# Cross-attention kernel: the preparation's bias sum moved to PSUM and GpSimd, its loads put on two queues

### What is the reference?

```python
def _attention(x, src, dist, bias, Wq, Wk, Wv, Wo, Wth, bth, Wto, bto):
    q = jnp.einsum('bfd,dnh->bfnh', x, Wq) * H ** (-0.5)
    k = jnp.einsum('btd,dnh->btnh', src, Wk)
    v = jnp.einsum('btd,dnh->btnh', src, Wv)
    hbias = jax.nn.relu(dist[..., None] @ Wth + bth)
    qs_bias = (hbias @ Wto + bto)[..., 0]
    logits = jnp.einsum('btnh,bfnh->bnft', k, q)
    logits = logits + bias + qs_bias[:, None]
    w = jax.nn.softmax(logits, axis=-1)
    out = jnp.einsum('bnft,btnh->bfnh', w, v)
    return jnp.einsum('bfnh,nhd->bfd', out, Wo)
...
for i in range(L):
    y = _attention(_norm(x), encoder_outputs, decoder_encoder_times_dist, enc_dec_attn_bias, Wq[i], Wk[i], Wv[i], Wo[i], Wth[i], bth[i], Wto[i], bto[i])
    x = x + y
    y = jax.nn.relu(_norm(x) @ Wf1[i] + bf1[i]) @ Wf2[i] + bf2[i]
    x = x + y
```

### What does the change do?

VectorE accumulates 26 of the 32 terms in PSUM (`ps_bias`, four banks), GpSimd six of them and the mask in SBUF, and one addition at the end joins the two. The fills are left with four banks; of the fills that aren't split, every second one is emptied by VectorE rather than every fifth. The first round's weights and context are issued from ScalarE's queue; the distance matrix is issued first on the other. Context buffers are doubled. The merge fills two banks at a time, its matmuls taking turns between the upper and lower 64 rows of the array. The last round's stores are no longer waited for before the loop.

```diff
-        bias_sum = sbuf(tmp, "bias_sum", [128, T])
-        ps = psum(tmp, "ps_pro", [128, 8, 512])
+        ps = psum(tmp, "ps_pro", [128, 4, 512])
+        ps_bias = psum(tmp, "ps_bias", [128, T])
+        BY_POOL = (4, 9, 14, 18, 22, 26)
+        BY_VECTOR = tuple(k for k in range(K) if k not in BY_POOL)
...
-            fills += [("merge", i, w, c) for w in range(2) for c in range(4)]
+            fills += [("merge", i, w, c) for w in range(2) for c in (0, 2, 1, 3)]
...
-        by_vector = [split[i] or i % 5 == 1 for i in range(len(fills))]
+        by_vector = [split[i] or i % 2 == 1 for i in range(len(fills))]
...
+            def add_first(n):
+                k = BY_POOL[n]
+                pool.wait_ge(pool_unit_ready, n + 1)
+                pool.tensor_scalar(pool_unit, pool_unit, gw_all[:, 2 * K + k:2 * K + k + 1], None,
+                                   ALU.mult).then_inc(pool_unit_step, 1)
...
+                pool.tensor_tensor(bias[:, 0, :], (bias[:, 0, :] if n else mask[:, :]), pool_unit, ALU.add).then_inc(
+                    pool_unit_step, 1)
...
+                    if odd == 0:
+                        emptied(pe, n - 3)
+                        continue
                     for k in range(4):
                         pair = 4 * part + k
+                        for rows_, to in ((slice(0, 64), ps[:, (n - 1) % 4, :]), (slice(64, 128), bank)):
...
+                            mm = pe.matmul(to[:, k * 128:(k + 1) * 128], lhs, rhs, start=True, stop=True)
+                    mm.then_inc(filled, 2)
...
         def _(act):
+            for w in range(3):
+                act.dma_start(raw[:, 0, w * 1024:(w + 1) * 1024], weights[w][L - 1]).then_inc(raw_in[0], 16)
+            act.dma_start(raw[:, 0, 3072:4096].rearrange("p (c d) -> p c d", d=128), wo_dram[L - 1]).then_inc(raw_in[0], 16)
+            act.dma_start(ctx_n[:, 0, :, :], v["ctx_dram"][B - 1]).then_inc(ctx_in[0], 16)
...
+                if k in BY_POOL:
+                    n = BY_POOL.index(k)
+                    if n:
+                        act.wait_ge(pool_unit_step, 2 * n)
+                    dst, ready = pool_unit, pool_unit_ready
...
-                    dve.scalar_tensor_tensor(out=bias[:, 0, :] if k == K - 1 else bias_sum[:, :], in0=first_unit[:, k % 2, :],
-                                             scalar=gw_all[:, 2 * K + k:2 * K + k + 1], in1=bias_sum[:, :],
-                                             op0=ALU.mult, op1=ALU.add).then_inc(first_added, 1)
+                        dve.scalar_tensor_tensor(out=ps_bias[:, :], in0=first_unit[:, n % 2, :], scalar=g, in1=ps_bias[:, :],
+                                                 op0=ALU.mult, op1=ALU.add).then_inc(first_added, 1)
...
+            dve.wait_ge(first_added, len(BY_VECTOR))
+            dve.wait_ge(pool_unit_step, 2 * len(BY_POOL))
+            dve.tensor_tensor(bias[:, 0, :], ps_bias[:, :], bias[:, 0, :], ALU.add).then_inc(first_added, 1)
```

More of the change, by code:

```diff
@@ L132, in cross_attention @@
     mask_loaded, mask_ready = sem("mask_loaded"), sem("mask_ready")
-    consts, parts_out = sem("consts"), sem("parts_out")
+    consts, parts_out = sem("consts"), (sem("parts_out_even"), sem("parts_out_odd"))
     prologue(nc, a, mem, sem, sbuf, psum, {**g_, **locals()})
@@ L252, in body @@
                         sp.wait_ge(mixing, at(s, NH, 0))
+                    else:
+                        for half in range(2):
+                            sp.wait_ge(parts_out[half], 32)
                     sp.dma_start(ctx_h[:, 1 - par, :, :, :], parts_dram[(s + 1) % B]).then_inc(ctx_next, 16)
@@ L676, in prologue @@
     ctx_t, side, ctx_h, q_t, w_score, w_value = (v[n] for n in ("ctx_t", "side", "ctx_h", "q_t", "w_score", "w_value"))
-    bias, mask, gw_all = v["bias"], v["mask"], v["gw_all"]
+    bias, mask, gw_all, unit = v["bias"], v["mask"], v["gw_all"], v["unit"]
+    pool_unit = unit[:, 0:2, :].rearrange("p a t -> p (a t)")
     x_t, x_n, bf1_t = v["x_t"], v["x_n"], v["bf1_t"]
@@ L685, in prologue @@
         raw = sbuf(tmp, "raw", [128, 2, 4 * NH * HD])
-        ctx_n = sbuf(tmp, "ctx_n", [128, NB, 128])
-        bias_sum = sbuf(tmp, "bias_sum", [128, T])
+        ctx_n = sbuf(tmp, "ctx_n", [128, 2, NB, 128])
         first_unit = sbuf(tmp, "first_unit", [128, 2, T])
@@ L690, in prologue @@
         bf1_rows = sbuf(tmp, "bf1_rows", [L * FC, 128])
-        ps = psum(tmp, "ps_pro", [128, 8, 512])
+        ps = psum(tmp, "ps_pro", [128, 4, 512])
+        ps_bias = psum(tmp, "ps_bias", [128, T])
         first_unit_ready, first_added = sem("first_unit_ready"), sem("first_added")
+        pool_unit_ready, pool_unit_step = sem("pool_unit_ready"), sem("pool_unit_step")
+        wto_scaled = sem("wto_scaled")
         filled = sem("filled")
@@ L698, in prologue @@
         raw_in = [sem(f"raw_in{i}") for i in range(2)]
-        ctx_in = sem("ctx_in")
+        ctx_in = [sem(f"ctx_in{i}") for i in range(2)]
         merged_out = sem("score_weights_out"), sem("value_weights_out")
@@ L702, in prologue @@
         rows, powed, gw_own = sem("rows"), sem("powed"), sem("gw_own")
-        mask_used = sem("mask_used")
         upper_ctx, lower_ctx = sem("upper_ctx"), sem("lower_ctx")
         uppers = sem("uppers")
+        BY_POOL = (4, 9, 14, 18, 22, 26)
+        BY_VECTOR = tuple(k for k in range(K) if k not in BY_POOL)
         fills = []
@@ L734, in store, with load_weights, load_context, store_parts @@
                     sp.dma_start(dst[L - 1 - i], (w_score, w_value)[w][:, :, :]).then_inc(merged_out[w], 16)
+            def load_weights(i):
+                for w in range(3):
+                    sp.dma_start(raw[:, i % 2, w * 1024:(w + 1) * 1024], weights[w][L - 1 - i]).then_inc(raw_in[i % 2], 16)
+                sp.dma_start(raw[:, i % 2, 3072:4096].rearrange("p (c d) -> p c d", d=128), wo_dram[L - 1 - i]).then_inc(raw_in[i % 2], 16)
+            def load_context(i):
+                sp.dma_start(ctx_n[:, i % 2, :, :], v["ctx_dram"][B - 1 - i]).then_inc(ctx_in[i % 2], 16)
+            def store_parts(i):
+                sp.wait_ge(lower_ctx, i + 1)
+                sp.dma_start(parts_dram[B - 1 - i], ctx_h[:, (i + 1) % 2, :, :, :]).then_inc(parts_out[i % 2], 16)
+            sp.dma_start(side[:, 0:T], v["side_dram"][0]).then_inc(side_in[0], 16)
             gw = gw_all[:, :].rearrange("p (l n) -> p l n", l=L)
@@ L746, in _ @@
                 sp.dma_start(gw[:, l, 3 * K:3 * K + 1], a["L0_xattn_bto"][l:l + 1, :].to_broadcast([128, 1])).then_inc(gw_in, 16)
-            sp.dma_start(side[:, 0:T], v["side_dram"][0]).then_inc(side_in[0], 16)
             sp.dma_start(x_all[:, :, :], v["x_dram"]).then_inc(x_in, 16)
             sp.dma_start(mask[:, :], v["mask_dram"][0:1, :].to_broadcast([128, T])).then_inc(mask_loaded, 16)
+            load_weights(1)
+            load_context(1)
             sp.dma_start(bf1_rows[:, :], a["L0_xattn_bf1"].rearrange("l (c p) -> (l c) p", p=128)).then_inc(bf1_in, 16)
[L751 to L767, removed]
-                    sp.dma_start(mask[:, :], v["mask_dram"][1:2, :].to_broadcast([128, T])).then_inc(mask_loaded, 16)
-                    sp.dma_start(side[:, T:2 * T], v["side_dram"][1]).then_inc(side_in[1], 16)
@@ L770, in _ @@
[L770 to L774, removed]
+            sp.dma_start(side[:, T:2 * T], v["side_dram"][1]).then_inc(side_in[1], 16)
+            for i in range(2, L):
+                store_parts(i - 2)
+                sp.wait_ge(filled, where[("turn_c", i - 2, 0, 3)] + 1)
+                load_context(i)
+                store(i - 2)
+                sp.wait_ge(filled, where[("merge", i - 2, 1, 3)] + 1)
+                load_weights(i)
+                if i == 2:
+                    sp.wait_ge(pool_unit_step, 2)
+                    sp.dma_start(mask[:, :], v["mask_dram"][1:2, :].to_broadcast([128, T])).then_inc(mask_loaded, 16)
@@ L775, in _ @@
+            store_parts(2)
+            store(2)
+            store_parts(3)
             sp.wait_ge(side_in[1], 16)
             for w in range(2):
-                sp.wait_ge(merged_out[w], 16 * L)
+                sp.wait_ge(merged_out[w], 16 * (L - 1))
         @block.gpsimd
@@ L796, in split_ctx @@
             def split_ctx(i):
[L798 to L801, removed]
+                pool.wait_ge(ctx_in[i % 2], 16 * (i // 2 + 1))
+                if i >= 2:
+                    pool.wait_ge(parts_out[i % 2], 16)
+                pool.tensor_copy(ctx_h[:, (i + 1) % 2, 0, :, :], ctx_n[:, i % 2, :, :]).then_inc(upper_ctx, 1)
                 pool.wait_ge(upper_ctx, i + 1)
-                pool.tensor_tensor(ctx_h[:, 0, 1, :, :], ctx_n[:, :, :], ctx_h[:, 0, 0, :, :], ALU.subtract).then_inc(lower_ctx, 1)
+                pool.tensor_tensor(ctx_h[:, (i + 1) % 2, 1, :, :], ctx_n[:, i % 2, :, :], ctx_h[:, (i + 1) % 2, 0, :, :],
+                                   ALU.subtract).then_inc(lower_ctx, 1)
+            def add_first(n):
[3 more added lines that the diff above has]
```

(75 more changed lines are left out.)

### Where does the old version spend its time?

How to read it: one execution, slowest core, us unless ns; L and a number is a source line. 1 busy time by engine, 2 the same in 40 slices (tenths; PEclk the granted TensorE clock), 3 DMA queues, 4 the chain that set the end, 5 groups by cost and what they waited for, 6 DMA issues and landing times. The chain is left out here.

```text
span 2289.1 us, 35015 instructions
## 1 busy us (share of the span) xinstructions
PE 2060.2 (90%) x12577; PEld 1372.4 (60%) x12577; DVE 1941.1 (85%) x3275; ACT 1903.9 (83%) x2201; POOL 1731.6 (76%) x733
## 2 busy tenths in 40 slices
PE   3769999999999999999999999999999999987779
PEld 3745656565655666565656665656565565665566
DVE  6989999999999999999999999899999999842541
ACT  5879999999989899999999899989999899732253
POOL 3438989888878888898879888888888788887200
PEclk8679999999999999999999999999999999998789
DMA  6748888889888988898797988888889778786300
GB/s 217 250 115 177 168 176 156 158 156 189 162 173 171 164 175 158 173 175 173 157 189 150 174 155 171 159 173 176 174 169 173 166 131 159 143 151 129 84 1 5
DMA packets 1100896, 359.06 MB, mean 157 GB/s; under 512 B 1075310, under 2 KB 1087284, under 8 KB 1092404
## 3 DMA queue, kind: packets, MB, share of 16 engines
q1 hardware_dynamic: 1096316, 356.61, 77.0%
q10 hardware_dynamic: 4408, 0.22, 0.1%
HBM read 75.47 MB, written 12.85 MB: 39 GB/s over the span
## 5 line engine op out<-in xcount | busy, mean ns | idle before, releaser
L469 ACT ACTIVATE unit<-side,gw_all 128x1024 f32<-128x1024 f32 x960 | 1135.4, 1235 | 4.7 <-PEq L684 3.2
L269 POOL TENSOR_TENSOR part<-probs,part 128x2048 f16<-128x2048 f32 x256 | 1047.0, 4090 | 20.5
L568 DVE SCALAR_TENSOR_TENSOR ps_g<-unit,gw_all,ps_g 128x1024 f32<-128x1024 f32 x720 | 925.4, 1285 | 56.7 <-PE ps_g L386 12.3
L372 PE MATMUL ps_u<-probs_t,ctx_h 128*128 128x256 f16 x6144 | 761.3, 275 | 39.7 <-DMA probs_t<-part 39.6
L372 PEld LDWEIGHTS ps_u<-probs_t,ctx_h 128*128 128x128 f16 x6144 | 602.9, 99 | 236.5 <-issue 151.6
L347 PE MATMUL ps_s<-ctx_t,q_t 128*128 128x512 f16 x3072 | 705.1, 379 | 0.0
L499 ACT ACTIVATE probs<-probs,negmax 128x2048 f32<-128x2048 f32 x256 | 512.4, 2002 | 205.8 <-DVE negmax L618 205.5
L265 POOL CAST part<-probs 128x2048 f16<-128x2048 f32 x256 | 483.8, 1890 | 256.7 <-ACT probs L499 256.3
L615 DVE CUSTOM_DVE_ANT_0 probs<-ps_s,bias 128x1024 f32<-128x1024 f32 x512 | 609.2, 1221 | 18.6 <-PE ps_s L347 9.6
L347 PEld LDWEIGHTS ps_s<-ctx_t,q_t 128*128 128x128 f16 x3072 | 300.8, 98 | 310.7 <-issue 3.1
L386 PE MATMUL ps_g<-unit,diag 128*128 128x512 f32 x720 | 351.8, 611 | 97.1 <-DVE ps_g L568 61.3
(11 more groups left out here) (196 smaller groups left out, 1335.9 us busy)
## 6 DMA issues: line engine op xcount, KB each, us to landing
side<-in_fside_BxSxS SPq DMA_DIRECT2D x16, 1024.0 KB, 7.3
mask<-in_mask_Bx1x1xS_ff SPq DMA_DIRECT2D x16, 1024.0 KB, 6.3
ctx_h<-ctx_parts SPq DMA_DIRECT2D x15, 1024.0 KB, 6.2
probs_t<-part SPq DMA_TRANSPOSE x512, 4.4
ctx_parts<-ctx_h SPq DMA_DIRECT2D x4, 1024.0 KB, 6.8
score_weights<-w_score SPq DMA_DIRECT2D x4, 1024.0 KB, 4.4
value_weights<-w_value SPq DMA_DIRECT2D x4, 1024.0 KB, 4.8
w<-in_L_ffn_w SPq DMA_DIRECT2D x16, 256.0 KB
```

The lines of the kernel that those rows point to most:

```text
L269: pool.tensor_tensor(part[:, j % 2, 1, :], probs[:, j % 2, :], part[:, j % 2, 0, :], ALU.subtract).then_inc(lower_part, 1)
L372: mm = pe.matmul(ps_u[:, 0:256], ctx_h[:, own, c_part, k, :], probs_t[:, par, p_part, k, :, :].rearrange("p h f -> p (h f)"), start=k == 0 ...
L469: act.activation(unit[:, m % 4, :], side[:, lo:lo + T // 2], ACT.Relu, scale=gw(to, k), bias=gw(to, K + k)).then_inc(unit_ready, 1)
L568: dve.scalar_tensor_tensor(out=bias[:, 1 - par, lo:hi] if k == K - 1 else ps_g[:, :], in0=unit[:, m % 4, :], scalar=gw(s + 1, 2 * K + k), ...
```

### How long did it take before?

| | us |
|---|---|
| median of 3 runs (2293.19 to 2303.5) | 2296.82 |
| profiled execution | 2291.1 |
| its span | 2289.1 |
| preparation, start to VectorE's last addition to the bias | 139.9 |
| VectorE / ScalarE / TensorE busy over the span | 1941.1 / 1903.9 / 2060.2 |
| GpSimd busy over the span | 1731.6 |

### What was expected?

VectorE was taken to bound the preparation: some 26 us freed less 12 us of added evictions leaves 14 us, and earlier loads may add 2 us, all reaching the end. Forecast 2281 us, range 2270 to 2295.

### What happened to the run time?

New time over old: 1.0025, so close to no change.

The changed kernel took 2302.31 us (median of 22 runs, 2294.18 to 2310.03), the kernel before 2297.11 us (22 runs, 2289.23 to 2303.5). The ratio is 1.0025, 95% interval 1.0015 to 1.0035. The profiled execution of the changed kernel has a span of 2293.4 us against 2289.1. The time forecast was 2281 us.

The account below looks back on a forecast made before the run.

Parts of the forecast that it names:

- That VectorE bounds the preparation before: Preparation, first 140 us before the main loop: VectorE sets its end, with 30 accumulations costing 89.1 us.
- the next one: From preparation to kernel end: the loop is unchanged, so what the preparation saves reaches the end one for one.
- The size of the work: VectorE in the preparation: 26 terms at about 2.57 us, 67 us, plus a final add of about 2.4 us.
- Four PSUM banks suffice: Preparation's fills: alternating row halves shortens the weight products if the halves overlap, which lets four banks suffice.
- the forecast 14 us: VectorE in the preparation: some 26 us freed against 12 us for 17 more evictions, a balance of 14 us.
- The overlap of row halves: Preparation's weight products on TensorE, 26.0 us for one of two groups: alternating row halves shortens them if the halves overlap.
- The term of +2 us for earlier loads: Start of the preparation: earlier loads on a second queue may bring 2 us more.
- GpSimd was slower than forecast: GpSimd in the preparation: six terms of roughly 7 us each, about 42 us beside its splits; should just keep up.
- The way to lose: Preparation: four banks and ScalarE waiting for GpSimd's terms stall evictions over 20 us, about 2305 us; slower overall 0.07.

### Why was the prediction wrong?

The prediction was that VectorE sets the end of the preparation, that the change takes a net 14 us of work from it, that earlier loads bring 2 us more, and that both reach the end: 2281 us. The kernel took 2302.31 us against 2297.11, 5.2 us slower. The main cause has two parts, both in the preparation. VectorE's sum started 7.2 us later because of the loads. And the stage, from the start of that sum to its last addition, stayed at 120.0 us: the 21.2 us of work saved on VectorE came back as 21.3 us of waiting, for the most part because the fills (TensorE's pieces of work, one PSUM bank each) had four banks in place of eight, so that TensorE no longer ran ahead of the engines that empty them.

- **That VectorE bounds the preparation before was right.** It was busy 114.7 of the 119.9 us of the stage. The step that failed is the next one, that what it saves is saved at the end. Being the bound held only as long as the other engines ran ahead of it, and the change took away what let them.
- **The size of the work was right, and even too small.** Accumulating into PSUM took 2351 ns for 2048 columns, not the forecast 2.57 us, against 2971 ns in SBUF. That is the time of the last accumulation in SBUF with GpSimd idle, 2.34 us, so PSUM brought the end of a conflict and no faster operation. GpSimd's subtraction fell from 6.01 to 4.08 us. So VectorE and GpSimd did hinder each other in SBUF. The Trainium skill's page "SBUF — State Buffer", section "Who interferes with whom", says that a VectorE operation with both inputs in SBUF contends with GpSimd's reads; the durations agree with it.
- **"Four PSUM banks suffice" was the step that failed most.** In the kernel before, four banks in place of eight and nothing else (main loop left out) lengthened the stage from 119.9 to 131.7 us, 11.8 us, and VectorE's idle time in it from 5.2 to 19.6 us; ScalarE's waits for TensorE's fills grew from 8.2 to 28.6 us. With four banks in both kernels, the changed one's stage was 13.0 us shorter, 118.7 us: the rest of the change was worth nearly the forecast 14 us, and the banks that it took cost almost the same. The 11.8 us compare a run without the main loop with one that has it, which made 1.3 us of difference in the changed kernel. In the changed kernel, two more banks cut what ScalarE and VectorE waited for fills from 29.6 to 17.5 us, and the stage by 2.5 us, though VectorE had 5.1 us more to do there. Each engine goes through its list in order, with evictions between long terms of 2.1 us (ScalarE) and accumulations of 2.35 us (VectorE). With few banks, TensorE stands until a certain eviction comes up in such a list; the engine that needs TensorE's next fill then holds back its own next term.
- **The overlap of row halves was real and didn't make four banks enough.** The merge products fell from 50.0 to 31.2 us. Making them bank by bank again gave TensorE 17 us more to do and freed each bank sooner, and the stage changed from 118.7 to 119.3 us only. So TensorE's work was not seen to be the limit, though the two effects may cancel in part.
- **The term of +2 us for earlier loads had the wrong sign: it cost 7.2 us.** TensorE did get its first weights at 16.8 us instead of 25.6, but VectorE's sum needs the gate weights, x and the distance matrix. The distance matrix, now issued first, had landed at 7.2 us; the gate weights and x behind it came only at 23.9 and 24.6 us, where ScalarE's first term had started at 17.7 us before. With the first loads put back on one queue (main loop left out in both) VectorE's first operation on the sum started at 20.2 us again, the last addition ended at 139.9 instead of 145.6 us, and the time fell from 307.97 to 303.32 us. Only putting the small loads ahead of the distance matrix didn't help: then that matrix was late, and the first term started at 25.4 us. The Trainium skill's page "DMA: Bandwidth & Descriptors", section "Queues, rings and completion order", says that each DMA engine takes turns between the queues that have work for it; the runs agree in so far as the late load changed with the order and the late start stayed, while the turns themselves stand in no row.
- **GpSimd was slower than forecast, and next to nothing waited for it.** A term took it 10.0 us (5.44 for the product, 4.54 for the sum), not 7, for which the prediction named no row; ScalarE waited only 0.7 us for it.
- **The way to lose was named, but given too little weight.** The prediction priced stalled evictions at more than 20 us and the time at 2305 us. The added waits came to 21.3 us. That 2305 lies so near is in part luck: it counts waits for GpSimd, which were small, and lacks the late start of 7.2 us, while more work was saved than forecast. The prediction called four banks sufficient because the products would be faster, which answers a question of TensorE's work; the question was its lead.

What stays open: with six banks VectorE still idles 17.7 us, against 5.2 in the kernel before, and no run isolates the reason. One candidate is the six terms that ScalarE makes for GpSimd, 12.5 us of its time in which it makes none for VectorE. In the changed kernel five of VectorE's ten waits for a term, 10.1 of their 16.6 us, came right behind such a term; but in all five ScalarE had waited for TensorE too, so the trace doesn't part the two. Giving 17 evictions back to ScalarE took 9.4 us of work from VectorE and shortened the stage by only 3.5 us, which shows that VectorE's work no longer sets the pace by itself, but not which link of the ring does. The whole kernel with more banks, or with its first loads on one queue, was not measured.

### What carries over to other kernels?

When buffers are taken from a pipeline to speed up its busiest engine, ask first how far the producer runs ahead, and price the buffers by a run that takes them away and changes nothing else: here that alone cost 11.8 us, as much as nearly all that the rest of the change gained (13.0 us). In a ring of in-order engines, work saved on one can come back as waiting when the lead is gone (here 21.2 us saved, 21.3 us waited). Before a second queue is added at the start of a kernel, list which loads release the engine that sets the end; here the bulk loads on the other queue delayed exactly those. And a price that is named for the losing case should be checked against what the design takes away, not only against the work that it shortens.

### What did the runs show that was not expected?

Small loads can wait long at the issuing engine as well as on the way. In the changed kernel the timeline shows SyncE (SPq) held for 7.4 us by four loads of 0.5 KB, which took 1.93 us to issue before:

```profile
3.65 7.37 SPq L770 DMA_DIRECT2D gw_all<-in_L_xattn_bto  x4
```

The DMA issues of the changed kernel in its first 30 us show the time to landing:

```profile
side<-in_fside_BxSxS SPq DMA_DIRECT2D x1, 1024.0 KB, 6.4
...
gw_all<-in_L_xattn_Wth SPq DMA_DIRECT2D x1, 64.0 KB, 10.9
...
gw_all<-in_L_xattn_bto SPq DMA_DIRECT2D x4, 0.5 KB, 13.2
```

A 1 MB load landed in 6.4 us, four of 0.5 KB in 13.2 us each (median). In the kernel before, where only the other gate weights were issued ahead of them, these took 8.1 us (median).

GpSimd's multiplication of 128x2048 float32 by one scalar took 5.44 us, while an addition of one scalar and a multiplication by another in one instruction took it 1.97 us on the mask, of the same size. No run here tells why.
